# Another order of the first loads, and the value projections moved behind the first score maxima

## What was changed

The identity matrix becomes the first load of ScalarE's queue, and the biases move to the other queue, between the two halves of the input. The cosine and sine tables get a semaphore each, so that the product with the cosine waits for the cosine alone. VectorE makes the two small sums over the identity before its first projection instead of behind it. TensorE makes the four projections one after the other; the two value projections follow the maximum tiles 31 and 35 of the lead, in banks of the score ring that the last placements have left, and ScalarE copies the values after all of its placement moves.

```diff
@@ -88,6 +88,7 @@
     PLACED = [(0, 0), (1, 0), (0, 1), (1, 1), (0, 2), (1, 2), (2, 0), (2, 1), (2, 2), (0, 3), (1, 3), (2, 3)]
     PLACED += [(3, j) for j in range(GROUPS)]
     FIRST, BATCH_OF = 3, 2
+    VALUES_AT = (STEPS - 1, STEPS + 3)
 
     MOVES = [(0, 0), (1, 0), (0, 1), (1, 1)] + [(t, side) for t in range(2, len(PLACED)) for side in range(2)]
     SCORE_HEADS, MAX_HEADS = (2, 0, 3, 1), (0, 2, 1, 3)
@@ -127,7 +128,7 @@
         outs, inverses = sb("b_outs", [P, 2, N]), xt
 
         x_loaded = [sem(f"a_x_loaded{k}") for k in range(2)]
-        angles_loaded = [sem(f"a_angles_loaded{k}") for k in range(2)]
+        cos_loaded, sin_loaded = [sem(f"a_cos_loaded{k}") for k in range(2)], [sem(f"a_sin_loaded{k}") for k in range(2)]
         weights_loaded = [sem(f"a_weights_loaded{z}") for z in range(2)]
         value_weights_loaded, bias_loaded = sem("a_value_weights_loaded"), sem("a_bias_loaded")
         ident_loaded = sem("a_ident_loaded")
@@ -192,8 +193,9 @@
         @block.sync
         def _(sp):
             sp.dma_start(w[:, 2:4], io["w0"][:, 2:4]).then_inc(weights_loaded[KEY], 16)
-            for k in range(2):
-                sp.dma_start(xt[:, k], io["xT"][:, k * N:(k + 1) * N]).then_inc(x_loaded[k], 16)
+            sp.dma_start(xt[:, 0], io["xT"][:, 0:N]).then_inc(x_loaded[0], 16)
+            sp.dma_start(bias[:], io["bias0"]).then_inc(bias_loaded, 16)
+            sp.dma_start(xt[:, 1], io["xT"][:, N:SEQ]).then_inc(x_loaded[1], 16)
             sp.dma_start(w[:, 0:2], io["w0"][:, 0:2]).then_inc(weights_loaded[QUERY], 16)
             sp.dma_start(w[:, 4], io["w0"][:, 4]).then_inc(value_weights_loaded, 16)
             sp.dma_start(bv[:], io["bv"][0:1]).then_inc(value_weights_loaded, 16)
@@ -277,12 +279,10 @@
 
         @block.scalar
         def _(act):
-            act.dma_start(bias[:], io["bias0"]).then_inc(bias_loaded, 16)
+            act.dma_start(identf[:], io["ident"]).then_inc(ident_loaded, 16)
             for k in range(2):
-                for t, name in ((cos, "cos0"), (sin, "sin0")):
-                    act.dma_start(t[:, k * N:(k + 1) * N], io[name][:, k * N:(k + 1) * N]).then_inc(angles_loaded[k], 16)
-                if k == 0:
-                    act.dma_start(identf[:], io["ident"]).then_inc(ident_loaded, 16)
+                act.dma_start(cos[:, k * N:(k + 1) * N], io["cos0"][:, k * N:(k + 1) * N]).then_inc(cos_loaded[k], 16)
+                act.dma_start(sin[:, k * N:(k + 1) * N], io["sin0"][:, k * N:(k + 1) * N]).then_inc(sin_loaded[k], 16)
 
             def take_high(i):
                 act.wait_ge(turned_ready, i + 1)
@@ -321,10 +321,8 @@
                 nc.scalar.activation(shift_t[:, u % 2], max_ps[0:SHIFTS * GH, bank_of("turn", u)], ACT.Copy).then_inc(shift_copied, 1)
 
             take_high(0)
-            read_value(0)
+            act.wait_ge(rows_ready, 2)
             take_high(1)
-            read_value(1)
-            act.wait_ge(rows_ready, 2)
             read_placed(*MOVES[0])
             take_high(2)
             read_placed(*MOVES[1])
@@ -332,6 +330,8 @@
             take_high(3)
             for t, side in MOVES[3:]:
                 read_placed(t, side)
+            for k in range(2):
+                read_value(k)
             copy_shift(0)
             for u in range(UNITS):
                 for kb in range(CPB):
@@ -351,23 +351,23 @@
         @block.vector
         def _(dve):
             nc.vector.memset(out_ps[:], 0.0).then_inc(out_cleared, 1)
+            dve.wait_ge(ident_loaded, 16)
+            by_side = identf[:].rearrange("p (g s r) -> p s g r", g=2, s=2)
+            nc.vector.tensor_reduce(unit_rows[:], by_side[:, :, :, 0:SHIFTS], AX.XY, ALU.add).then_inc(rows_ready, 1)
+            nc.vector.tensor_reduce(kept_rows[:], by_side, AX.XY, ALU.add).then_inc(rows_ready, 1)
             dve.wait_ge(bias_loaded, 16)
             for i, (z, k) in enumerate(SIDES):
                 at = slice(k * N, (k + 1) * N)
                 plain, other = max_ps[:, i % 2 * 2], max_ps[:, i % 2 * 2 + 1]
-                dve.wait_ge(angles_loaded[k], 2 * 16)
                 dve.wait_ge(projected, i + 1)
+                dve.wait_ge(cos_loaded[k], 16)
                 nc.vector.scalar_tensor_tensor(out=cos_part[:, i % 2], in0=plain, scalar=bias[:, 2 * z:2 * z + 1],
                                                in1=cos[:, at], op0=ALU.add, op1=ALU.mult)
+                dve.wait_ge(sin_loaded[k], 16)
                 nc.vector.scalar_tensor_tensor(out=sin_part[:, i % 2], in0=other, scalar=bias[:, 2 * z + 1:2 * z + 2],
                                                in1=sin[:, at], op0=ALU.add, op1=ALU.mult).then_inc(angled, 1)
                 dve.wait_ge(angled, i + 1)
                 nc.vector.tensor_tensor(turned[:, i], cos_part[:, i % 2], sin_part[:, i % 2], ALU.add).then_inc(turned_ready, 1)
-                if i == 0:
-                    dve.wait_ge(ident_loaded, 16)
-                    by_side = identf[:].rearrange("p (g s r) -> p s g r", g=2, s=2)
-                    nc.vector.tensor_reduce(unit_rows[:], by_side[:, :, :, 0:SHIFTS], AX.XY, ALU.add).then_inc(rows_ready, 1)
-                    nc.vector.tensor_reduce(kept_rows[:], by_side, AX.XY, ALU.add).then_inc(rows_ready, 1)
 
             def split(u):
 
@@ -418,8 +418,6 @@
                 pe.wait_ge(low_ready, i + 1)
                 if t >= BANKS:
                     pe.wait_ge(place_read, moved(t - BANKS))
-                elif t > 0:
-                    pe.wait_ge(value_read, t)
                 for part, source in enumerate((high, low)):
                     last = nc.tensor.matmul(score_ps[:, place_bank(t)], place[:, z, part, j * P:(j + 1) * P], source[:, i],
                                             start=(part == 0), stop=(part == 1))
@@ -429,7 +427,7 @@
                 if k == 0:
                     pe.wait_ge(value_weights_loaded, 2 * 16)
                     pe.wait_ge(ones_set, 1)
-                pe.wait_ge(x_loaded[k], 16)
+                pe.wait_ge(place_read, moved(next(t for t in reversed(range(len(PLACED))) if place_bank(t) == k)))
                 nc.tensor.matmul(score_ps[:, k], ones[:], bv[:], start=True, stop=False)
                 for c in range(CPT):
                     last = nc.tensor.matmul(score_ps[:, k, c * P:(c + 1) * P], xt[:, k, c * P:(c + 1) * P], w[:, 4], start=False, stop=(c == CPT - 1))
@@ -484,12 +482,8 @@
                     nc.tensor.matmul(out_ps[32 * h:32 * h + VW], v[:, kb, unit_at(u)[0] * GH + h], probs[:, n % PROBS],
                                      start=(kb == 0), stop=(kb == CPB - 1)).then_inc(probs_used, 1)
 
-            project(0)
-            project(1)
-            project_values(0)
-            project_values(1)
-            project(2)
-            project(3)
+            for i in range(len(SIDES)):
+                project(i)
             pe.wait_ge(place_ready, 2 * TERMS)
             for t in range(FIRST):
                 place_rows(t)
@@ -500,6 +494,8 @@
                     for t in range(more, min(more + BATCH_OF, len(PLACED))):
                         place_rows(t)
                     more += BATCH_OF
+                if m in VALUES_AT:
+                    project_values(VALUES_AT.index(m))
             for u in range(UNITS):
                 j, half = unit_at(u)
                 pe.wait_ge(shift_loaded[u % 2], (u // 2 + 1) * SHIFTS * 2 * 16)
@@ -512,6 +508,7 @@
                             pe.wait_ge(probs_ready, n - BANKS + 1)
                         else:
                             pe.wait_ge(place_read, len(MOVES))
+                            pe.wait_ge(value_read, 2)
                         nc.tensor.matmul(score_ps[:, n % BANKS], k_[rows_of(h), pair_of(j, h), kb * P:(kb + 1) * P],
                                          q[rows_of(h), pair_of(j, h), half * N:(half + 1) * N], start=True, stop=True).then_inc(scored, 1)
                         if at % 2 == 0:
```

## The program it belongs to

```python
# x: (4, 1024, 128); 16 heads of 8; wq, wk, wv, wo: (128, 128)
q = x @ wq.T + bq
k = x @ wk.T + bk
v = x @ wv.T + bv
q, k, v = (t.reshape(b, s, 16, 8).transpose(0, 2, 1, 3) for t in (q, k, v))
q = q * cos + rotate_half(q) * sin          # cos, sin: tables by token and dimension
k = k * cos + rotate_half(k) * sin
attn = softmax(einsum('bhqd,bhkd->bhqk', q, k) / sqrt(8))
out = einsum('bhqk,bhkd->bhqd', attn, v) ... @ wo.T + bo
x = layernorm(x + out)
```

## The kernel as it stood

| what | value |
|---|---|
| median of 3 runs | 429.92 us (429.67 to 430.58) |
| the profiled execution | 431.69 us, span 429.9 us on its slowest core |
| TensorE busy | 369.2 us (86%) |
| VectorE busy | 265.4 us (62%) |
| ScalarE busy | 244.7 us (57%) |
| GpSimd busy | 76.1 us (18%) |
| read from HBM | 8.44 MB, 20 GB/s over the span |

### One profiled run, no edit

The page is one execution under the profiler, slowest core; times in us unless marked ns, Lnnn a source line. Parts: engine busy times, 40 slices in busy tenths (PEclk is TensorE's granted clock), DMA queues, the critical chain, the costliest instruction groups (busy, mean ns, idle before and its releaser), DMA issues. The chain is left out here.

```text
span 429.9 us, 6048 instructions; the slowest of 8 cores (423.5 to 429.9 us)
## 1 busy us (share of the span) xinstructions
PE 369.2 (86%) x2138; PEld 216.0 (50%) x2138; DVE 265.4 (62%) x586; ACT 244.7 (57%) x477; POOL 76.1 (18%) x96
## 2 busy tenths in 40 slices
PE   3988899999999999999883589579999999967771
PEld 1534353333333333333220557459999999965331
DVE  0479999999999999994000053545345554793336
ACT  1169448888888888888882043245543457622432
POOL 2520000010102033101010311233332242412000
PEclk9599859999999999999999699899999999985855
DMA  6000055100000000000000000000000000000000
GB/s 176 8 0 3 0 183 179 51 27 3 27 3 27 3 27 2 27 3 27 3 26 10 17 0 2 1 2 0 2 2 1 2 2 0 2 0 2 1 0 24
DMA packets 10560, 9.35 MB, mean 22 GB/s; under 512 B 4929, under 2 KB 7649, under 8 KB 10402
## 3 DMA queue, kind: packets, MB, share of 16 engines
q1 hardware_dynamic: 9666, 7.85, 6.2%
q10 hardware_dynamic: 864, 1.12, 0.9%
HBM read 8.44 MB, written 0.33 MB: 20 GB/s over the span
## 5 line engine op out<-in xcount | busy, mean ns | idle before, releaser
L394 DVE TENSOR_REDUCE b_half_max<-b_max_ps 128x1 f32<-128x512 f32 x256 | 158.0, 680 | 7.5 <-PE b_max_ps L448 5.6
L343 ACT ACTIVATE b_early<-b_score_ps 128x512 f32<-128x512 f32 x256 | 133.1, 603 | 35.2 <-PE b_score_ps L515 34.8
L515 PE MATMUL b_score_ps<-b_q,b_k 64*128 64x512 f32 x256 | 92.1, 455 | 6.1 <-ACT b_early L343 5.9
L448 PE MATMUL b_max_ps<-b_k,b_q 64*128 64x512 f32 x256 | 82.4, 459 | 2.5 <-ACT b_q L300 1.1
L515 PEld LDWEIGHTS b_score_ps<-b_q,b_k 64*128 64x128 f32 x256 | 41.3, 187 | 85.8 <-ACT b_early L343 77.3
L484 PE MATMUL b_out_ps<-b_early,b_v 128*9 128x512 f32 x512 | 67.5, 600 | 0.0
L448 PEld LDWEIGHTS b_max_ps<-b_k,b_q 64*128 64x128 f32 x256 | 42.5, 192 | 17.2 <-DVE b_half_max L394 9.6
L254 POOL TENSOR_TENSOR held_attended<-b_outs,a_xt 128x512 f32<-128x512 f32 x8 | 10.2, 1276 | 190.1 <-DMA a_xt<-inverse_rows 190.1
L1051 DVE SCALAR_TENSOR_TENSOR d_state<-d_state,held_keep,d_ps 128x512 f32<-128x512 f32 x14 | 10.5, 747 | 30.6 <-PE d_ps L1128 29.6
L890 ACT ACTIVATE d_qkv<-d_ps 128x256 f32<-128x256 f32 x32 | 11.9, 383 | 29.7 <-DVE d_by_sin L963 29.7
L389 DVE RECIPROCAL b_inverted<-b_by_token 128x16 f32<-128x16 f32 x8 | 2.0, 245 | 33.6 <-DMA b_by_token<-b_outs 33.6
(11 more groups left out here) (167 smaller groups left out, 511.4 us busy)
## 6 DMA issues: line engine op xcount, KB each, us to landing
a_xt<-inverse_rows SPq DMA_DIRECT2D x8, 256.0 KB
b_wqkv<-in_wqkv SPq DMA_DIRECT2D x1, 1536.0 KB, 9.4
b_early<-in_cos ACTq DMA_DIRECT2D x2, 256.0 KB, 6.4
a_xt<-in_xT SPq DMA_DIRECT2D x2, 256.0 KB, 6.1
b_early<-in_sin ACTq DMA_DIRECT2D x2, 256.0 KB, 9.3
b_q<-b_shift_t SPq DMA_DIRECT2D x32, 4.0 KB
held_w<-in_w SPq DMA_DIRECT2D x2, 256.0 KB, 7.8
held_residual<-in_x SPq DMA_DIRECT2D x1, 512.0 KB, 4.1
```

Source lines behind the costliest of these rows:

```text
L343: nc.scalar.activation(probs[:, n % PROBS], score_ps[:, n % BANKS], ACT.Exp, scale=float(1.0 / np.sqrt(np.float32(HD)))).then_inc(probs_re ...
L394: nc.vector.tensor_reduce(half_max[:, u % 2, qb, keys, at:at + 1], max_ps[:, bank_of("max", m)], AX.X, ALU.max).then_inc(max_read, 1)
L448: nc.tensor.matmul(max_ps[:, bank_of("max", m)], q[rows_of(hh), pair_of(j, hh), first:first + P], k_[rows_of(hh), pair_of(j, hh), keys * N ...
L515: nc.tensor.matmul(score_ps[:, n % BANKS], k_[rows_of(h), pair_of(j, h), kb * P:(kb + 1) * P], q[rows_of(h), pair_of(j, h), half * N:(half ...
```

## Forecast, written ahead of the run

TensorE's program order bounds the start, VectorE the lead, then a ScalarE and TensorE loop. 4.1 us gained at the start less 1.0 us for values in the lead gives 3.1 us, so 426.8 us, range 422.8 to 429.4.

## Measured

Run time stayed within half a per cent, up by 0.44%.

The changed kernel took 431.59 us against 429.78 us (medians of 14 runs each): a ratio of 1.0044, with a 95% interval of 1.0023 to 1.0066. It is slower, by about 1.9 us. Some executions run in a slower state, with a lower clock on the cores of one die; the ratios, and the spans of many executions given further down, leave these out.

What follows compares the result with a forecast made beforehand.

Steps and rivals of the forecast that it cites:

- The charge of 1 us for the values in the lead: In the lead: value projections take about 1.7 us each at high clock, mostly hidden by four banks; 0.5 us each charged.
- the strongest way to the other side: In the lead: low clock, value projections 4.0 us each, VectorE starves 2.5 us twice, about 431 us; 0.10 for slower.
- The gain at the start, 4.1 us: Before the first maximum: value work leaves, projections 2 and 3 end near 21.5 us, first maximum near 24.1 us.
- near 25.1 us: Before the first maximum: where the forecast read projections 2 and 3 to end in the kernel before.
- The load that TensorE waits for hardly moves: At the start: the awaited load stays nearly in place, so the same low clock is expected from 13.5 us.
- That the rest follows the first exponential: After the lead: the ScalarE and TensorE loop repeats every 2.58 us, so an earlier first score moves the whole rest.

Runs made afterwards that it cites:

- the repetition on one chip: The changed kernel, unchanged, measured once more on the chip of the runs with the loads put back: ratio 1.0033 (1.0003 to 1.0063) to the kernel before.

## Afterwards

### Why the prediction was wrong

The forecast was 3.1 us faster; the kernel became 1.9 us slower. The main cause: the two value projections, moved into the lead, run there at least in part at the 1.2 GHz level on 14 of 16 cores (two traces), take up to 4.0 us each in place of 2.1 us, and VectorE, which paces the lead, starves behind them. The lead from the first maximum tile to the first exponential grew from 30.1 to 34.0 us on the mean core, more than the 3.3 us that the start had gained on a usual core. Of these 3.9 us, 0.8 us remain without any value work (30.9 us), 0.2 us are the projections at full clock (31.1 us on the 2 cores that had it; with the loads put back two more cores had it, at 31.1 and 31.9 us), and 2.9 us are the low clock. Moving the same projections four maximum tiles forward, where the clock was still full on all eight cores, brought the lead to 32.2 us and the time to 428.95 us against 430.23 us for the kernel before; leaving them out brought 30.9 us and 427.75 us.

1. *The charge of 1 us for the values in the lead* is the step that failed. It assumed 1.7 us for each projection at full clock, with the ring of four maxima covering most of it. Where the clock was full it was nearly right: 2.1 us each and a lead of 31.1 us, on 2 of 16 cores. On the others at least a part ran at the low level, and the lead came to 32.6 to 35.6 us. The kernel before already showed such a fall: its granted clock was 0.87 over that stretch on the recorded core, and in three traces it went to 0.50 behind the last placement on all 24 cores. It hurt little there, since only maximum tiles ran in it. The prediction named this very case as the strongest way to the other side, at about 431 us, with 0.10 for slower; it was the likely case.

2. *The gain at the start, 4.1 us*, had about the right size by luck. Projections 2 and 3 were to run at the low clock, as the value work had on the core that the profile shows. Their matmuls took mostly 1.02 us, and the first maximum came at 20.3 us in place of the forecast 24.1 us. But that recorded core was an exception: of 24 cores in three traces of the kernel before it is the only one with values at the low clock (7.9 us in place of 4.2 us). On the usual core the first maximum started at 23.7 us, not at 28.2 us. So the move took away 4.2 us, not 7.9 us, and the gain was 3.3 us. (The forecast's own end of the projections, "near 25.1 us", was read too early: the last matmul starts at 24.65 us and takes 1.02 us, and the 4.1 us follow from 25.7 us.) The wait of the first tile also changed hands: before, it waited 1.1 us for ScalarE's move into `q`; now, on 14 of 16 cores, 0.75 to 0.78 us for VectorE, which has four projections to turn in a row.

3. *"The load that TensorE waits for hardly moves"* was wrong by nearly a microsecond. With the biases third in the queue, the query weights are issued at about 2.6 us, where the kernel before issues them at 2.1 us; they land at 11.0 us in place of 10.1 us on the mean core, and TensorE waits for them ahead of projection 1 on 34 of 48 cores instead of 4 of 32. With the load order and VectorE's two sums put back, the first maximum came 0.9 us sooner and the time was that of the kernel before (0.9996, 0.9963 to 1.0029). With the new order and the values at their old place, the kernel was 0.8% slower than before (1.0083, 1.0048 to 1.0118); there 9 of 16 cores made at least a part of the values at the low clock. Whether the biases, the identity or the sums weigh most was not separated.

4. *That the rest follows the first exponential* held as far as single traces can tell: the exponentials took 169.6 to 170.1 us and the remainder 201.4 to 202.8 us with and without the change.

The sum for the mean core is then: 3.3 us gained at the start, 3.9 us given back in the lead, 0.6 us later in all. The metric lost more than its mean core. In the repetition on one chip, the mean of the eight spans went from 425.4 us (23 executions of the kernel before) to 426.2 us (11 of the changed one), but the longest span from 428.5 to 429.9 us, since the eight lie further apart: their standard deviation is 2.7 us in place of 1.9 us. With the projections at full clock on all cores, four tiles forward, it is 1.5 us. So some 0.8 us of the loss there are the mean core's, and some 0.6 us come from cores that differ more. In the first measurement the changed kernel had about the same spans (426.3 and 429.9 us); those of the kernel before are not on record beside it.

On this clock the Trainium skill, "TensorE: Matmul & The Clock Gate", section "A second HAM failure mode: psum-queue depth-cycling", tells of a bf16 kernel that cycles through PSUM banks and whose TensorE pauses so often between groups of matmuls that its clock goes back and forth between half and full. The trace agrees with the back and forth: behind the last placement the lead cycles through four banks at VectorE's pace, and the granted clock of the slowest core was 0.51 from 39.5 to 50 us, 1.00 to 53 us and 0.56 to 56 us. That the pauses are the reason is shown by no run here.

### What to carry to other kernels

Work that is moved off a path is priced at the clock and the slack of its new place, not of its old one: look at the granted clock of the window that it goes to, and put heavy matmuls directly behind other dense ones rather than into a stretch that another engine paces. Where the metric is the slowest core, the core on the page may be the odd one, so read the same row on all cores before a duration from it goes into the sum. A small load put ahead of the one that TensorE waits for has a price too: here the awaited weights landed 0.9 us later with the new order. Look for the wait, and for the clock behind it, before calling the order free.

### What the runs showed of the hardware

- Two float32 records of one 128x512 matmul with 128 rows took 1.02 us at the high clock and 2.05 us at the low one, and the value bias, with one row, took as much: 1.12 and 2.07 us. So the matmul of one row was no cheaper than the one of 128.
- TensorE's clock differs from core to core in one execution: both value projections of the changed kernel took 1.12 + 1.16 us on core 7 and up to 2.07 + 2.08 us on core 0, and these cores ended 10.1 us apart (419.8 and 429.9 us).
- Behind the last placement, where TensorE has hardly more than maximum tiles, at VectorE's pace, the granted clock fell from 1.00 to 0.50 on all 24 cores in three traces of the kernel before, between 41.1 and 50.1 us.
- The clock column stands at 1.00 until the first change that a core's trace records, also where the engine is slow: in the kernel with the values put back it says 1.00 for core 1 from 12 to 16 us (third number from the end of this row), where 128x512 matmuls took 1.91 and 2.07 us; the first change on record there is at 25.9 us. Ahead of that the durations tell the level, not the column.

```profile
12.00:16.00 4.00, 4.00 (x5) 0.94 (x4) 1.66 (x3) 0.63 (x1) 1.26 (x1) 1.00 0.00 0
```
